# One edge stage of a graph network: the running maxima leave in feature-major order, the maximum's scan reads its resets and logits elsewhere, and TensorE's steps are reordered

### Which function is being tuned?

```python
def _L3_gnn_ref(x, edge_index, edge_attr, W_l, b_l, W_r, b_r, W_e, att, bias, gamma, beta):
    src, dst = (edge_index[0], edge_index[1])
    xl = (x @ W_l + b_l).reshape(n, HEADS, C)          # HEADS = 4, C = 16
    xr = (x @ W_r + b_r).reshape(n, HEADS, C)
    e = (edge_attr @ W_e).reshape(-1, HEADS, C)
    g = jax.nn.leaky_relu(xl[src] + xr[dst] + e, NEG_SLOPE)
    logits = jnp.einsum('ehc,hc->eh', g, att)
    amax = jax.ops.segment_max(logits, dst, num_segments=n)
    ex = jnp.exp(logits - amax[dst])
    denom = jax.ops.segment_sum(ex, dst, num_segments=n)
    alpha = ex / (denom[dst] + 1e-16)
    msg = xl[src] * alpha[..., None]
    out = jax.ops.segment_sum(msg, dst, num_segments=n).reshape(n, HEADS * C) + bias
...
```

### What does the change do?

The maximum's scan takes its resets from a new tile `fall`, which a DMA broadcasts to all features, and its logits straight from their PSUM bank; ScalarE's copy of the logits goes. The maxima no longer ride through TensorE to `t3`: SyncE stores one row per head of `top` to a new feature-major table `tops`, so VectorE's mix of denominators and maxima and ScalarE's scaled copy of the maxima go, and TensorE turns the denominators back alone. The carried maximum is copied by ScalarE. TensorE's and ScalarE's lists get a new order, and `theirs` four buffers. `finish_4` fetches the heads' last maxima from `tops`: it works out the place where the first half's last segment lies, gathers four values and spreads them by TensorE. Indentation is cut by eight blanks.

```diff
+mk, fall = ([sb(c, f"{n}{i}", [P, W], BF16) for i in range(AHEAD)] for n in ("mk", "fall"))
...
+theirs = [sb(c, f"theirs{i}", [P, W]) for i in range(4)]
...
@@ -1650,26 +1651,31 @@
             s, row = g.slot(AHEAD), snapped(sp, g.row)
             wait_from(sp, resets, g.n - AHEAD + 1)
             wait_from(sp, owned, g.n - AHEAD + 1)
+            wait_from(sp, maxed, g.n - AHEAD + 1)
             for h in range(2):
                 sp.dma_start(first[s][0:g.p, :, h, :], by_edge(start, h, row, g.w)).then_inc(first_in[s], 16)
                 sp.dma_start(ea[s][0:g.p, :, h, :], by_edge(ea16, h, row, g.w)).then_inc(first_in[s], 16)
                 sp.dma_start(mk[s][h * D:(h + 1) * D, 0:g.w], marks[0][h, 0:1, ds(row, g.w)].to_broadcast((D, g.w))).then_inc(mk_in[s], 16)
+                sp.dma_start(fall[s][h * D:(h + 1) * D, 0:g.w], marks[0][h, 1:2, ds(row, g.w)].to_broadcast((D, g.w))).then_inc(fall_in[s], 16)
             sp.dma_start(rs[s][:, 0:g.w], marks[0][:, 1, ds(row, g.w)]).then_inc(first_in[s], 16)
 
-        each_group(sp, (0, load))
+        def store_top(g):
+
+            s = g.slot(2)
+            sp.wait_ge(maxed, g.n + 1)
+            sp.dma_start(tops[:, ds(snapped(sp, g.row), g.w)], top[s][0:P:HC, 1:1 + g.w]).then_inc(tops_out[s], 16)
+
+        each_group(sp, (0, load), (5, store_top))
...
@@ -1694,13 +1700,16 @@
             wait_from(pe, drained, g.n)
             turn_to_edges(nc, p_out[:, :].rearrange("p (c q) -> p c q", c=C), run[g.slot(2)], g, ident).then_inc(rowed, 1)
 
-        def edge_inputs(g):
+        def first_rows(g):
             s = g.slot(AHEAD)
             pe.wait_ge(first_in[s], 80 * g.turn(AHEAD) + 80)
             wait_from(pe, owned, g.n)
             turn_in_order(nc, p_first, first[s], g, ident).then_inc(turned_first, 1)
+
+        def edge_rows(g):
+            s = g.slot(AHEAD)
             wait_from(pe, featured, g.n)
-            wait_from(pe, drained_small, g.n - LAG)
+            wait_from(pe, drained_small, g.n - 2)
...
@@ -1716,30 +1725,28 @@
             wait_from(pe, leaked, g.n)
             nc.tensor.matmul(p_pre[:, 0:g.w], WE[:, :], eat[s][:, 0:g.w], start=True, stop=False)
             pe.wait_ge(gotten, g.n + 1)
-            nc.tensor.matmul(p_pre[:, 0:g.w], ident[:, :], theirs[s][:, 0:g.w], start=False, stop=True).then_inc(summed_ea, 1)
+            nc.tensor.matmul(p_pre[:, 0:g.w], ident[:, :], theirs[g.slot(4)][:, 0:g.w], start=False, stop=True).then_inc(summed_ea, 1)
...
         def small_back(g):
 
-            pe.wait_ge(mixes, g.n + 1)
-            if not g.late:
-                pe.wait_ge(featured, g.n + LAG + 1)
+            pe.wait_ge(dens, g.n + 1)
+            if g.it is not None or g.base + 2 <= NG:
+                pe.wait_ge(featured, g.n + 3)
             else:
                 pe.wait_ge(drained_small, g.n)
-            turn_to_edges(nc, p_small[:, :].rearrange("p (c q) -> p c q", c=C), mixed[g.slot(2)], g, ident).then_inc(smalls, 1)
+            turn_to_edges(nc, p_small[:, :].rearrange("p (c q) -> p c q", c=C), den[g.slot(2)], g, ident).then_inc(smalls, 1)
 
         def score(g):
             pe.wait_ge(leaked, g.n + 1)
             wait_from(pe, summed, g.n - 1)
             nc.tensor.matmul(p_logit[g.slot(2)][:, 0:g.w], AT[:, :], act_in[g.slot(2)][:, 0:g.w], start=True, stop=True).then_inc(scored, 1)
-            wait_from(pe, mixes, g.n)
+            wait_from(pe, falls, g.n)
             nc.tensor.matmul(p_reset[:, 0:g.w], sel2[:, :], rs[g.slot(AHEAD)][:, 0:g.w], start=True, stop=True).then_inc(resets, 1)
 
-        each_group(pe, (1, gathered_rows), (0, edge_inputs), (1, add_edge_terms), (3, turn_back), (3, small_back), (1, score))
...
 
         def their_rows(g):
             act.wait_ge(turned_got, g.n + 1)
-            wait_from(act, weighted, g.n - 1)
-            nc.scalar.activation(by_place(theirs[g.slot(2)], g), by_block(p_got, g), ACT.Copy).then_inc(gotten, 1)
+            wait_from(act, weighted, g.n - 3)
...
             s = g.slot(2)
@@ -1760,10 +1767,12 @@
             s = g.slot(2)
             act.wait_ge(shifted, g.n + 1)
             nc.scalar.activation(p_logit[s][:, 0:g.w], p_logit[s][:, 0:g.w], ACT.Exp).then_inc(grown, 1)
+            if not g.last:
+                wait_from(act, lefts, g.n)
+                nc.scalar.activation(top[1 - s][:, 0:1], top[s][:, W:W + 1], ACT.Copy).then_inc(carried, 1)
             act.wait_ge(falls, g.n + 1)
             wait_from(act, summed, g.n - 1)
             nc.scalar.activation(decay[s][:, 0:g.w], expo[s][:, 0:g.w], ACT.Exp).then_inc(decayed, 1)
-            nc.scalar.activation(p_reset[:, 0:g.w], top[s][:, 1:1 + g.w], ACT.Identity, scale=for_top[:, 0:1]).then_inc(topped, 1)
...
             small = p_small[0:g.p, :].rearrange("p (c h a f) -> p c h a f", h=2, a=HEADS, f=HC)
-            for q in range(2):
-                ins = nc.scalar.activation(rows[s][0:g.p, :, :, D + q * HEADS:D + (q + 1) * HEADS].rearrange("p h c f -> p c h f"),
-                                           small[:, :, :, :, q], ACT.Copy)
-            ins.then_inc(drained_small, 1)
+            nc.scalar.activation(rows[s][0:g.p, :, :, D:D + HEADS].rearrange("p h c f -> p c h f"),
+                                 small[:, :, :, :, 0], ACT.Copy).then_inc(drained_small, 1)
...
-        def keep_logits(g):
-            act.wait_ge(scored, g.n + 1)
-            wait_from(act, maxed, g.n - 1)
-            nc.scalar.activation(logit[g.slot(2)][:, 0:g.w], p_logit[g.slot(2)][:, 0:g.w], ACT.Copy).then_inc(logits, 1)
-
-        each_group(act, (1, their_rows), (0, edge_rows), (2, exps), (1, fifths), (3, to_rows), (3, store), (1, keep_logits))
+        act.wait_ge(zeroed, 4)
+        each_group(act, (2, exps), (1, fifths), (3, to_rows), (3, store), (0, their_rows), (0, edge_rows))
...
-        dve.wait_ge(zeroed, 4)
+        for t in rows:
+            nc.vector.memset(t[:, :, :, D + HEADS:T3], 0.0).then_inc(zeroed, 1)
+        nc.vector.memset(top[0][:, 0:1], NEG).then_inc(zeroed, 1)
...
         def maximum(g):
             s = g.slot(2)
-            wait_from(dve, topped, g.n - 1)
-            if g.zero:
-                nc.vector.memset(top[s][:, 0:1], NEG).then_inc(carried, 1)
-            else:
-                dve.wait_ge(maxed, g.n)
-                nc.vector.tensor_copy(top[s][:, 0:1], top[1 - s][:, W:W + 1]).then_inc(carried, 1)
-            dve.wait_ge(carried, g.n + 1)
-            dve.wait_ge(logits, g.n + 1)
-            dve.wait_ge(resets, g.n + 1)
-            nc.vector.tensor_tensor_scan(top[s][:, 1:1 + g.w], p_reset[:, 0:g.w], logit[s][:, 0:g.w], top[s][:, 0:1], ALU.add, ALU.max).then_inc(maxed, 1)
+            wait_from(dve, tops_out[s], 16 * g.turn(2))
+            wait_from(dve, maxed, g.n)
+            wait_from(dve, decayed, g.n - 1)
+            dve.wait_ge(scored, g.n + 1)
+            dve.wait_ge(fall_in[g.slot(AHEAD)], 32 * g.turn(AHEAD) + 32)
+            nc.vector.tensor_tensor_scan(top[s][:, 1:1 + g.w], fall[g.slot(AHEAD)][:, 0:g.w], p_logit[s][:, 0:g.w],
...
 
         def exponents(g):
 
             s = g.slot(2)
             dve.wait_ge(maxed, g.n + 1)
             nc.vector.tensor_tensor(p_logit[s][:, 0:g.w], p_logit[s][:, 0:g.w], top[s][:, 1:1 + g.w], ALU.subtract).then_inc(shifted, 1)
+            wait_from(dve, carried, g.n)
+            dve.wait_ge(resets, g.n + 1)
             nc.vector.tensor_tensor(p_reset[:, 0:g.w], top[s][:, 0:g.w], p_reset[:, 0:g.w], ALU.add).then_inc(lefts, 1)
             dve.wait_ge(lefts, g.n + 1)
...
             wait_from(dve, dens, g.n)
-            wait_from(dve, mixes, g.n - 1)
+            wait_from(dve, smalls, g.n - 1)
             nc.vector.tensor_tensor_scan(den[s][:, 0:g.w], decay[s][:, 0:g.w], p_logit[s][:, 0:g.w],
                                          0.0 if g.zero else den[1 - s][:, W - 1:W], ALU.mult, ALU.add).then_inc(dens, 1)
             dve.wait_ge(dens, g.n + 1)
-            nc.vector.tensor_tensor(p_logit[s][:, 0:g.w], theirs[s][:, 0:g.w], p_logit[s][:, 0:g.w], ALU.mult).then_inc(weighted, 1)
-            dve.wait_ge(topped, g.n + 1)
-            wait_from(dve, smalls, g.n - 1)
-            nc.vector.scalar_tensor_tensor(out=mixed[s][:, 0:g.w], in0=den[s][:, 0:g.w], scalar=for_den[:, 0:1], in1=p_reset[:, 0:g.w],
-                                           op0=ALU.mult, op1=ALU.add).then_inc(mixes, 1)
+            nc.vector.tensor_tensor(p_logit[s][:, 0:g.w], theirs[g.slot(4)][:, 0:g.w], p_logit[s][:, 0:g.w], ALU.mult).then_inc(weighted, 1)
...
-        sp.dma_start(carry[:, :], t3[H - 1:H, :].to_broadcast((P, T3))).then_inc(small_in, 16)
+        sp.dma_start(carry[:, 0:D + HEADS], t3[H - 1:H, 0:D + HEADS].to_broadcast((P, D + HEADS))).then_inc(small_in, 16)
+        with nc.allow_non_contiguous_dma(reason="the heads' maxima where the first half ends"):
+            sp.dma_start(carry[:, D + HEADS:T3], tops[0:HEADS, H - 1:H].rearrange("a o -> o a").to_broadcast((P, HEADS))).then_inc(small_in, 16)
...
     def _(pool):
```

(108 more changed lines are left out.)

2 lines of the change are left out of this document (1 added, 1 removed).

### What did one profiled run look like?

The page is one execution under the profiler, slowest core; times in us unless marked ns, Lnnn a source line. Parts: engine busy times, 40 slices in busy tenths (PEclk is TensorE's granted clock), DMA queues, the critical chain, the costliest instruction groups (busy, mean ns, idle before and its releaser), DMA issues. The chain is left out here.

```text
span 5976.4 us, 57806 instructions
## 1 busy us (share of the span) xinstructions
PE 3875.9 (65%) x12134; PEld 2170.3 (36%) x12134; DVE 3858.3 (65%) x4586; ACT 1848.3 (31%) x3478; POOL 3534.9 (59%) x3662
## 2 busy tenths in 40 slices
PE   3556669765555555555555358778877887777860
PEld 2334446432333333333333224444444444444430
DVE  9988887653333333333333457887788778888775
ACT  1233335461111111111111123443344334444330
POOL 5440025337777777777777676666666666666632
PEclk7666667776666666666666556665677666666665
DMA  8666569715444444444444234343344334334420
GB/s 188 218 190 203 177 168 272 120 35 127 116 118 118 118 118 119 118 119 118 119 118 107 52 76 88 87 87 83 84 88 88 83 85 86 87 86 88 85 58 21
DMA packets 1372199, 674.80 MB, mean 113 GB/s; under 512 B 1049375, under 2 KB 1252761, under 8 KB 1371141
## 3 DMA queue, kind: packets, MB, share of 16 engines
q1 hardware_dynamic: 1095862, 338.24, 24.3%
q0 software_dynamic: 116848, 124.33, 11.6%
q10 hardware_dynamic: 159390, 211.24, 10.1%
HBM read 344.06 MB, written 329.35 MB: 113 GB/s over the span
## 5 line engine op out<-in xcount | busy, mean ns | idle before, releaser
L1681 POOL DMA_INDIRECT got<-tabg,ix x1568 | 1479.7, 944 | 809.2 <-issue 425.6
L1489 POOL DMA_INDIRECT got<-tabg,ix x1568 | 1482.5, 945 | 487.4 <-issue 477.6
L1587 DVE TENSOR_TENSOR_SCAN own<-mk,own,p_first 128x512 f32<-128x512 bf16 x195 | 248.8, 1276 | 1010.4 <-PE p_first L169 1005.9
L176 PEld LDWEIGHTS p_out<-ident,run 128*128 128x128 f32 (+1 forms) x3136 | 597.5, 220 | 600.2 <-issue 542.5
L1509 PE MATMUL p_inter<-hid,W 128*128 128x512 f32 x392 | 394.2, 1109 | 568.0 <-DVE run L1595 568.0
L176 PE MATMUL p_out<-ident,run 128*128 128x128 f32 (+1 forms) x3136 | 717.2, 383 | 65.2 <-DVE run L490 48.2
L1541 ACT ACTIVATE gate<-p_gate,BF 128x512 f32<-128x512 f32 x196 | 134.5, 686 | 992.3 <-PE p_gate L1511 991.8
L1733 PE MATMUL p_logit<-act_in,AT 128*128 128x512 f32 x392 | 273.5, 786 | 238.1 <-DVE act_in L1850 238.1
L1844 DVE TENSOR_TENSOR p_pre<-own,p_pre 128x512 f32<-128x512 f32 x196 | 136.1, 694 | 439.8 <-PE p_pre L1719 439.8
L169 PE MATMUL p_first<-ident,first 128*128 128x128 f32 x1568 | 367.3, 381 | 66.7 <-DMA rs<-marks 61.3
L605 ACT ACTIVATE rows<-p_out 128x512 f32<-128x512 f32 x392 | 229.5, 597 | 531.0 <-PE p_out L176 509.0
(11 more groups left out here) (333 smaller groups left out, 7300.1 us busy)
## 6 DMA issues: line engine op xcount, KB each, us to landing
t<-rows ACTq DMA_DIRECT2D x195, 512.0 KB
first<-start SPq DMA_DIRECT2D x780, 128.0 KB
t<-rows ACTq DMA_DIRECT2D x195, 288.0 KB
got<-tabg,ix POOLq DMA_INDIRECT x3136
start<-zeros SPq DMA_DIRECT2D x100, 500.0 KB
ea<-in_ea_dram SPq DMA_DIRECT2D x390, 128.0 KB
mk<-marks SPq DMA_DIRECT2D x780, 64.0 KB
start<-zeros SPq DMA_DIRECT2D x195, 256.0 KB
```

The source lines that it names most:

```text
L176: mm = nc.tensor.transpose(bank[0:g.p, cc, :], by_place(t, g)[:, :, cc], ident[:, :])
L1489: nc.gpsimd.indirect_dma_start(got[s][0:g.p, cc, h, :], None, tabg, bass.IndirectOffsetOnAxis(ap=ix[0:g.p, g.n, h, cc:cc + 1], axis=0)).th ...
L1587: nc.vector.tensor_tensor_scan(own[s][:, 0:g.w], mk[m][:, 0:g.w], p_first[s][:, 0:g.w], prime[:, 0:1] if g.zero else own[1 - s][:, W - 1:W ...
L1681: nc.gpsimd.indirect_dma_start(got[s][0:g.p, cc, h, :], None, tabg, bass.IndirectOffsetOnAxis(ap=ix[0:g.p, g.n, h, cc:cc + 1], axis=0)).th ...
```

### How fast was the old version?

| | before |
|---|---|
| time, median of 3 (lowest to highest) | 5972.57 us (5963.78 to 5984.49) |
| the profiled execution | 5978.15 us, its span 5976.4 us |
| mean granted TensorE clock | 0.662 of full speed |
| busy in the span | PE 3875.9, DVE 3858.3, POOL 3534.9, PEld 2170.3, ACT 1848.3 us |
| `edges_4`, first to last maximum scan | 3491.1 to 5801.4 us |
| window 4300 to 5500 us (1200 us) | PE 949.87, DVE 965.89, POOL 767.69, ACT 482.21 us busy; granted clock 0.67; DMA share 0.40, 86 GB/s |

### Faster or slower?

Run time went down by 5.5%.

| | before | after |
|---|---|---|
| time, median (lowest to highest) | 5968.17 us (5957.86 to 5984.49, 4 runs) | 5640.33 us (5634.12 to 5646.77, 4 runs) |
| ratio, 95% interval | | 0.9448 [0.9424, 0.9473] |
| span of the profiled execution | 5976.4 us | 5639.3 us |
| mean granted clock | 0.662 | 0.71 |
| `edges_4`, one group (first to last L1828/L1829 start, over 195) | 11.84 us | 10.135 us |

What follows compares the result with a forecast made beforehand. GpSimd's gathers were to become the limit of `edges_4`, with TensorE's lower-clock stretches making 10.3 to 10.4 us a group. 5973 - 283 + 5 = 5695 us; predicted 5700 us, range 5645 to 5790.

Steps and rivals of the forecast that it cites:

- VectorE's wait for TensorE and TensorE's for VectorE: In `edges_4`, VectorE's 2.27 us a group before the add and TensorE's 2.38 us for VectorE should nearly go.
- Which part does it: In `edges_4`, the new TensorE order puts each step one tick behind its producer, so both waits should nearly go.
- The floors: Least times per `edges_4` group: VectorE 8.8 us, TensorE 9.6 us at the clock granted before, GpSimd's gathers 10.05 us.
- The step that failed: In `edges_4`, TensorE's lower-clock stretches, partly made up by four gather buffers, give 10.3 to 10.4 us a group; 283 us saved.
- The step that was passed over: In `edges_4`, the extra broadcasts and stores of maxima run on SyncE's queue beside the rest; no time was charged.
- The end stage: `finish_4` gains a chain of small operations and one gather ahead of its 49: about +5 us, an estimate.
- The slower outcome: In `edges_4`, added broadcasts or a busier VectorE stretch gather issue to 1.5 us: 12.0 us a group, near 6015 us; slower 0.03.

### Why the prediction named the right way and too small a gain

The main cause of the measured outcome: before the change TensorE and VectorE held each other in a ring of waits, 11.84 us a group: TensorE made the resets only after VectorE's mix of the group before, and VectorE's next add only came after TensorE's three sets of turns and its sums. The change opened it, and a group then ran at 10.135 us, held by a new ring through SyncE's queue, with the gathers' floor (the least time a group can take for GpSimd's eight gathers alone) of 10.0 us just under it. 195 groups times 1.705 us are 333 us of the 337 us between the two profiled spans. The medians moved by 328 us, from 5968.17 to 5640.33 us (ratio 0.9448, 0.9424 to 0.9473).

**That VectorE's wait for TensorE and TensorE's for VectorE would nearly go: held.** VectorE's 2.2 us a group before the add (184.3 us in 85 groups of before) is absent from the list of waits after, and so are TensorE's before the logits and the resets (102.9 and 103.8 us in the same 1000 us of before). TensorE doesn't stand less for it: 258.9 us in 85 times of 98.7 groups, now until ScalarE has copied rows out of a bank, which costs nothing while others set the group.

**Which part does it: both, each alone.** The prediction put the waits down to the new order. With only the new order in the kernel before, 9.97 us a group and 5619.76 us; with the old order put back in the changed kernel, 10.24 us and 5659.23 us. Each removes one link of the same ring (the resets' wait for the mix, or the three sets of turns between the resets and the sums), and either is enough to come down near 10 us. That in the second case it is the freed bank, and not the shorter work, is read from the trace and was not run by itself. So the parts don't add. The new order alone did at least as well as the whole change (ratio 0.9415, 0.9382 to 0.9448): the shorter work of VectorE and ScalarE bought nothing at this floor. Only with six gathers of eight and the store issued first did both parts show: 8.87 us a group, where VectorE's old work alone is 9.5 us (954.00 us busy in the 100.3 groups of 1000 us), and 9.375 us with the old order put back.

**The floors: VectorE and GpSimd right.** The prediction had 8.8 us for VectorE; without the two limits above it, a group took 8.87 us. (It read 67 waits in 800 us as 11.94 us a group where the trace has 11.84 us, so VectorE's and TensorE's floors came out 0.1 us high; nothing hangs on that.) It had 10.05 us for the gathers; where they were the limit, a group took 9.97 and 9.99 us.

**The step that failed: 10.3 to 10.4 us a group, because TensorE's stretches at the lower clock would stick out over the gathers.** This is the term that was too small: it gave 283 us where the same term measured 333 us. The prediction took TensorE's busy time at the clock granted before, 9.6 us a group, as fixed. It was not: in 4300 to 5300 us TensorE was busy 792.55 us for 84.5 groups before, 9.4 us each, and 739.86 us for 98.7 groups after, 7.5 us each, for the same products. The granted clock of that stretch rose from 0.67 to 0.77. TensorE then had 2.6 us of idle time a group to absorb the low stretches, and they cost nothing: with the store issued first the group took 9.99 us, the gathers' own floor, and with two of the eight gathers left out as well it went down to VectorE's 8.87 us, so TensorE was not the limit even there. The rest of the sum missed little: 5 us in the starting time (5973 us for 5968.17 us) and 2 us in the end stage.

**The step that was passed over: "the extra broadcasts and stores of maxima run on SyncE's queue beside this".** They don't run beside it. SyncE issues nine loads and then the store; the loads wait for the maximum's scan, and a later scan waits for the store to have left its buffer. VectorE waited 1.24 us a group for it. With the store issued one tick earlier and ahead of the loads the kernel took 5617.71 us (0.9402, 0.9371 to 0.9433), 9.99 us a group; with six gathers of eight and the store left behind the loads it stayed at 5636.21 us, while both together took 5384.87 us. So this ring, not the gathers that the prediction named, is the limit of the changed kernel; that the two differ by only 0.15 us is why the named floor still came close. This miss worked against the first one: without it the gain would have been larger by 20 to 30 us.

**The end stage: +5 us forecast, +3.3 us measured** (from the last group's exponents to the end 173.8 us before, 177.1 us after).

**The slower outcome** (gathers stretched to 1.5 us by the added traffic) did not come: a gather took 944 ns and then 946 ns, with 0.30 us between two, though the DMA share of the stretch rose from 0.40 to 0.52.

### What carries over to other kernels?

When two changes cut the same ring of waits, price the ring, not the parts: either may bring the whole gain, and the next floor (here the gathers' issue, 10.0 us a group) tells how much. A store added behind loads in one issuing queue closes a ring of its own if the loads wait for the producer that the store must free; add up issue, landing and the producer, and put the store ahead of the loads. An engine's busy time at a changing clock is not a fixed floor, since its idle time also moves when the waits do.

### What did the runs show of the hardware?

TensorE's granted clock rose with the change, from 0.67 to 0.77 over 4300 to 5300 us, and its share of busy time doesn't account for that: it was busy 792.55 us of these 1000 us at 0.67 before, 739.86 us at 0.77 after, and 807.29 us at 0.80 with the old order, six gathers and the store first. In the trace of before TensorE stood twice a group, 1.2 us each time in the mean and at most 1.4 and 1.7 us; the sums from 4408.72 us took 1.15 and 1.13 us there, while behind the next two such pieces the stretch from 4419.4 to 4423.2 us ran them at a granted 0.50 (1.2 GHz) throughout, 2.07 and 2.08 us. After the change the idle time of a group mostly lies in one piece (258.9 us in 85 times). In the group below the clock is low behind such a piece and high for the rest of the work; in another, behind 4.7 us of idle time, it was 0.50 from 4802 to 4810 us (window, PE busy, PEld, DVE, ACT, POOL, granted clock, DMA share, GB/s):

```profile
4411.60:4415.80 4.20, 0.00 (x0) 0.01 (x1) 4.13 (x7) 2.47 (x6) 3.17 (x4) 0.92 0.42 82
4415.80:4418.70 2.90, 2.88 (x7) 1.20 (x8) 2.83 (x4) 1.07 (x2) 2.29 (x3) 0.52 0.93 220
4418.70:4422.60 3.90, 3.90 (x21) 2.38 (x19) 2.75 (x4) 0.00 (x0) 2.99 (x4) 1.00 0.29 55
```

That idle time lowers the clock and sustained work restores it agrees with the Trainium skill, "TensorE: Matmul & The Clock Gate", section "What's actually happening": the gate is at half rate by default and activity releases it. The trace shows 0.92, 0.52 and 1.00 in the three stretches. That the joined idle time is what raised the mean to 0.77 was not tested by a run of its own.
